# x1 stored into the output, and the normalised tiles added to it by accumulating DMAs

## The chip, the cores and the metric

The kernel runs on one core of one Trainium2 chip, in float32. The metric is the device time of one execution in microseconds (us); the number quoted for a kernel is the median of several executions. Beside it stands one profiled execution, whose trace gives every duration below. PE is the matrix engine, DVE the vector engine, ACT the scalar engine, POOL is GpSimd, and SP only issues DMAs. DMAs issued by SP or ACT have their descriptors made in hardware (the queues q1 and q10 of the trace), those issued by POOL in software (queue q0).

## The reference, cut to what matters

The input x has shape (2, 1024, 64, 64). Layer 0 is a bottleneck with a deformable 3x3 convolution: 1x1 convolution to 256 channels, offsets from a 3x3 convolution, bilinear gathers at nine taps, 1x1 convolution back to 1024 channels, residual and relu. Its result is called x1 here. Layer 1 projects x1 three times to 512 channels, forms per-image sums of the products, a polynomial y of one projection t, and then

```
z   = einsum('oc,bchw->bohw', Wz, y)             # 1024 channels
mu  = mean(z over c, h, w);  var = mean((z - mu)**2)
zn  = (z - mu) * rsqrt(var + eps) * gn_w + gn_b  # per channel: z * FA + FB
out = zn + x1                                     # x1 is the result of layer 0
```

The mean and the variance are over all channels and pixels of one image, so no tile of z can be finished until the last tile of its image has been computed. The change concerns the last two lines alone.

## The kernel before, in words

The pixels of both images are cut into 16 chunks of 512 pixels (ALLC = 16, eight per image). All matrix products use three float32r multiplications (high times high, high times low, low times high) in `product`, L196. The program is one static list of instructions for each engine, ordered by hand with semaphores.

The stages follow one another: the convolutions of layer 0, stored into DRAM tables, the gathers from those tables (POOL, then ACT and DVE), and beside the gathers the expansion and the three projections, one chunk c at a time. For each chunk the expansion gives x1 in the SBUF tile XF. ACT stores XF to DRAM in two halves of 1 MB (`store_x1`, L782), into internal tensors d["x1"][n] of shape [128, 8, 512]. XF is reused by the next chunk once the store has landed (`load_xf`, L497). The projection t is stored in d["t"].

Then comes the z stage, L1649 on PE: for each chunk zc it makes KIN = 8 tiles of 128 channels by 512 pixels, 128 tiles in all, which are numbered i = 8 zc + k. Tiles 0 to 63 belong to image 0 and 64 to 127 to image 1 (ZT = 64). The second operand of a chunk is made from t: POOL loads it into TB (L655 to L658), once the chunk before has used TB (`yl_done`), ACT scales it (`y_scale`), DVE multiplies (`y_square`), ACT and DVE split it (`y_high`, `y_low`).

For each tile i, ACT copies the PSUM bank to the SBUF tile Z[i % 71] (`z_evict`, L987; ZRING = 71), and DVE takes its statistics (`stats`, L1388). Six PSUM banks are used in turn, so PE can be at most six tiles ahead of `z_evict`. `z_evict(i)` for i of 71 and more waits until the output of tile i - 71 has left (L992). In the loops of ACT (L1003) and DVE (L1429) the instructions stand in a fixed order: for k = 6 of a chunk, `y_high` and `y_low` of the next chunk come ahead of `z_evict(i)` and `stats(i)`.

Image 0 is finished beside the z stage of image 1, by the schedule `adds_by`, L160: first one tile for each tile of image 1, later three for each two. A tile is finished in three steps. DVE computes z * FA + x1 (`add_x1`, L1417), ACT adds FB (`fin`, L999), and SP issues the store of 256 KB (`store_out`, L556), with at most NOUT = 8 stores in flight. The tile of x1 is loaded back from d["x1"] by SP: for image 0 in pieces of 256 KB into the four buffers XS, which share a queue with the stores (L569 to L574). For image 1 it is loaded in pieces of 512 KB into 16 buffers XT, each of which holds two tiles; all 16 loads are issued as their buffers come free near the end of the z stage (L575 to L583), the other 16 follow between the stores (L584 to L588).

After the last tile of image 1, `fin_mean(1)` and `fin_scale(1)` make FA and FB, and then the 64 tiles of image 1 are finished with PE idle. This last part is called the tail below.

Of the kernel before, what the change touches and what calls it, by code (L numbers as in the profile page):

```python
# [156 lines left out]
def sums_due(k):  # L157

    return [p for p in range(PAIRS) for e in [next(i for i, n in enumerate(ENDS) if n >= TAPS * p + TAPS)] if e + (2 if e < len(F_ENDS) - 2 else 1) == k]
def adds_by(x):  # L160

    return max(0, min(64, max(x - 3, 3 * (x - 5) // 2)))
# [28 lines left out]
def at_least(eng, sem, value):  # L191
    if value > 0:
        eng.wait_ge(sem, value)
# [29 lines left out]
def program(nc, d):  # L223
# [68 lines left out]
    WZH, WZL = m.put("wzh", [128, KIN, KCP, 128], f32r, at=R1), m.put("wzl", [128, KIN, KCP, 128], f32r, at=G_AT)  # L292
    XB = [m.put(f"xb{i}", [128, 2, NPX], at=G_AT + 16 * KB + 4 * KB * i) for i in range(2)]
    XS = [m.put(f"xs{i}", [128, NPX], at=G_AT + 16 * KB + 2 * KB * i) for i in range(4)]
    TB = m.put("tb", [128, KCP, NPX], at=A_AT)
# [6 lines left out]


    early = [z_at[57], z_at[59], z_at[61], A_AT, A_AT + 4 * KB, R5 + 32 * KB]
    XT = XB + [m.put(f"xt{i}", [128, 2, NPX], at=at) for i, at in enumerate(early + [at + 4 * KB * i for i in range(4) for at in (R1, G_AT)])]

# [19 lines left out]
    def sem(name):  # L326
        used.append(nc.alloc_semaphore(name))
        return used[-1]

    def sems(name, n):  # L330
        return [sem(f"{name}{i}") for i in range(n)]
# [29 lines left out]
    mu_done, var_done, fin_chain, fstd_done, fin_ready = sem("mu_done"), sem("var_done"), sem("fin_chain"), sem("fstd_done"), sem("fin_ready")  # L361
    xs_in, xb_in, sum_done, o_done, out_done = sems("xs_in", len(XS)), sems("xb_in", len(XT)), sem("sum_done"), sem("o_done"), sems("out_done", NOUT)

# [41 lines left out]

    def x1_slot(j):
        return (j - ZT // 2) % len(XT)

    def x1_before(j):

        return max((i + 1 for i in range(ZT // 2, j) if x1_slot(i) == x1_slot(j)), default=ZT // 2)

    def x1_count(j):
        return sum(1 for i in range(ZT // 2, j + 1) if x1_slot(i) == x1_slot(j))

# [14 lines left out]
    with nc.Block() as block:  # L430

        @block.sync
        def _(sp):
# [73 lines left out]
            for s in range(ALLC + 1):  # L507
# [15 lines left out]
                if s > 4 and s % 4 == 3:  # L523
                    table((s - 7) // 4)


            def load_acl(p):
# [6 lines left out]
            for c in range(ALLC):  # L534
                n = c + 1
                if n < ALLC:
                    if n > 1:
                        load_acl(2 * n)
                    for h in range(2):
                        load_xf(n, h)  # L540
                    if n > 1:
                        load_acl(2 * n + 1)
                else:
                    for w in range(2 + GROUPS, 6 + GROUPS):
                        stage(w)

            def load_xs(i):
                at_least(sp, sum_done, i - len(XS) + 1)
                sp.dma_start(XS[i % len(XS)][:], d["x1"][i // KIN][:, i % KIN, :]).then_inc(xs_in[i % len(XS)], 16)

            def load_x1(j):
                slot = x1_slot(j)
                sp.wait_ge(sum_done, 2 * x1_before(j))
                sp.dma_start(XT[slot][:], d["x1"][j // 4][:, 2 * (j % 4):2 * (j % 4) + 2, :]).then_inc(xb_in[slot], 16)

            def store_out(i):  # L556
                n, k = i // KIN % CHUNKS, i % KIN
                sp.wait_ge(o_done, i + 1)
                at_least(sp, out_done[i % NOUT], 16 * (i // NOUT))
                sp.dma_start(out_v[i // (KIN * CHUNKS)][:, k, n * NPX:(n + 1) * NPX], Z[i % ZRING][:]).then_inc(out_done[i % NOUT], 16)  # L560

            def all_out(n):
                for i in range(n - NOUT, n):
                    sp.wait_ge(out_done[i % NOUT], 16 * (i // NOUT + 1))

            for h in range(2):
                sp.wait_ge(x1_out[h], 16 * ALLC)

            for i in range(len(XS)):  # L569
                load_xs(i)  # L570
            for i in range(ZT):
                if i + len(XS) < ZT:
                    load_xs(i + len(XS))
                store_out(i)  # L574
            for j in range(len(XT)):  # L575
                if j == len(XB):
                    all_out(ZT)
                if j == len(XB) + 3:
                    sp.wait_ge(yl_done, KCP * ALLC)
                if j >= len(XB) + len(early):  # L580

                    sp.wait_ge(z_done, IMGS * ZT - KIN + 2 * ((j - len(XB) - len(early)) // 2) + 2)
                load_x1(ZT // 2 + j)  # L583
            for i in range(ZT, IMGS * ZT):  # L584
                store_out(i)
                j = i // 2 + len(XT)
                if i % 2 and j < ZT:
                    load_x1(j)  # L588
            all_out(IMGS * ZT)

        @block.gpsimd
        def _(pool):
# [59 lines left out]

            pool.wait_ge(fold_done, PAIRS)
            pool.wait_ge(g_used[0], UNITS)
            for zc in range(ALLC):  # L655
                pool.wait_ge(t_out, 16 * KCP * (zc + 1))
                at_least(pool, yl_done, KCP * zc)
                pool.dma_start(TB[:], d["t"][zc]).then_inc(t_in, 16)  # L658

        @block.scalar  # L660
        def _(act):
# [120 lines left out]
            def store_x1(n, h):  # L782
                act.wait_ge(x1_done, KIN * n + 4 * h + 4)
                act.dma_start(d["x1"][n][:, 4 * h:4 * h + 4, :], XF[:, 4 * h:4 * h + 4, :]).then_inc(x1_out[h], 16)

# [213 lines left out]
            def fin(i):  # L999
                act.wait_ge(sum_done, i + 1)  # L1000
                nc.scalar.activation(Z[i % ZRING][:], Z[i % ZRING][:], ACT.Identity, bias=FB[i // ZT][:, i % KIN:i % KIN + 1]).then_inc(o_done, 1)  # L1001

            for i in range(IMGS * ZT):  # L1003
                zc, k = divmod(i, KIN)
                if zc + 1 < ALLC and k == KIN - 2:
                    for kk in range(KCP):
                        y_high(zc + 1, kk)
                z_evict(i)
                if zc + 1 < ALLC and 2 <= k < 2 + KCP:
                    y_scale(zc + 1, k - 2)  # L1010
                if i == ZT + 3:
                    fin_std(0)

                for j in range(adds_by(i - ZT - 2), adds_by(i - ZT - 1)):
                    fin(j)
# [5 lines left out]
        def _(v):  # L1021
# [383 lines left out]
            def fin_scale(img):  # L1405
                f = FIN[img]
                v.wait_ge(fstd_done, img + 1)
                nc.vector.reciprocal(f[:, 5:6], f[:, 4:5]).then_inc(fin_chain, 1)
                v.wait_ge(fin_chain, 6 * img + 4)
                nc.vector.tensor_scalar(FA[img][:], GN[:, 0, :], f[:, 5:6], None, ALU.mult).then_inc(fin_chain, 1)  # L1410
                v.wait_ge(fin_chain, 6 * img + 5)
                nc.vector.tensor_scalar(FB[img][:], FA[img][:], f[:, 2:3], None, ALU.mult).then_inc(fin_chain, 1)
                v.wait_ge(fin_chain, 6 * img + 6)
                nc.vector.tensor_tensor(FB[img][:], GN[:, 1, :], FB[img][:], ALU.subtract).then_inc(fin_ready, 1)
                v.wait_ge(fin_ready, img + 1)

            def add_x1(i):  # L1417
                j, k = i // 2, i % KIN
                if i < ZT:
                    v.wait_ge(xs_in[i % len(XS)], 16 * (i // len(XS) + 1))  # L1420
                    x1 = XS[i % len(XS)][:]
                else:
                    v.wait_ge(xb_in[x1_slot(j)], 16 * x1_count(j))
                    x1 = XT[x1_slot(j)][:, i % 2, :]
                nc.vector.scalar_tensor_tensor(out=Z[i % ZRING][:], in0=Z[i % ZRING][:], scalar=FA[i // ZT][:, k:k + 1], in1=x1,  # L1425
                                               op0=ALU.mult, op1=ALU.add).then_inc(sum_done, 1)

            v.wait_ge(cst_in, 48)
            for i in range(IMGS * ZT):  # L1429
# [6 lines left out]
                if i == ZT:  # L1436
                    fin_mean(0)
                for j in range(adds_by(i - ZT - 1), adds_by(i - ZT)):
                    add_x1(j)
                stats(i)  # L1440
# [5 lines left out]
            fin_scale(1)  # L1446
            for i in range(ZT, IMGS * ZT):
                add_x1(i)

# [229 lines left out]
def build(nc, d):  # L1679
    def dram(name, shape):  # L1680
        return nc.dram_tensor(name, shape, fp32, kind="Internal").ap()
# [4 lines left out]
    d["acc"] = [dram(f"acc{p}", [128, 2, CMID]) for p in range(PAIRS)]  # L1686
    d["x1"] = [dram(f"x1_{n}", [128, KIN, NPX]) for n in range(ALLC)]
    d["t"] = [dram(f"t{n}", [128, KCP, NPX]) for n in range(ALLC)]
# [52 lines left out]
```

## Time and profile before

| | |
|---|---|
| Median of the timed runs | 2368.64 us (2366.94 to 2370.11, 3 runs) |
| Profiled execution | 2367.01 us, span of its trace 2365.2 us |
| PE busy | 2244.2 us, 95% of the span |
| DVE, ACT, POOL busy | 67%, 53%, 32% of the span |
| DMA | 684.76 MB, mean 290 GB/s |
| z stage | from about 1928 to 2289 us |
| Tail | 2289 to 2365 us |

The span is the time from the first to the last instruction of the trace; the execution's own time is 1.8 us longer. The page cuts the span into 40 slices and gives the busy share of each engine in tenths. PEclk is the granted clock of PE in tenths of full speed. "GB/s" counts each transferred byte once. In a wait, the name behind the arrow is what released the waiting engine.

### The profile page before, as it was taken

To read this page: it belongs to the slowest core of one execution; us is meant where nothing else is said; L and a number is where in the kernel's file an instruction comes from. 1 tells how busy PE (TensorE), PEld (TensorE's weight loads), DVE (VectorE), ACT (ScalarE), POOL (GpSimd) and SP (SyncE) were. 2 spreads that over 40 slices of the span, in tenths; PEclk is the share of its full clock that TensorE was granted. 3 is DMA by queue.
4 is the path that set the end of the run, shared out by engine and by line. 5 is a ranking of instruction groups with operands and counts; after the bars stand their busy time and mean duration, and the time that the engine had idled before them with its cause. 6 is when DMAs were issued, how large, how long until landed. Compare 5 with 4: busy or idle time off the path is not lost.

```text
span 2365.2 us, 29898 instructions
## 1 busy us (share of the span) xinstructions
PE 2244.2 (95%) x10252; PEld 1858.0 (79%) x10252; DVE 1574.1 (67%) x3177; ACT 1247.4 (53%) x2432; POOL 762.4 (32%) x706
## 2 busy tenths in 40 slices
PE   8999999989979999999999999999999999999970
PEld 6888888877868788888888888888888878887750
DVE  4213227658477888898889888988884324557855
ACT  6444444433455565566566566565552324446745
POOL 0100012324223564465467666766560000000000
PEclk9999999999989999999999999999999999999985
DMA  9998989999998998998889899999993111118869
GB/s 311 316 314 275 314 292 397 405 400 387 363 366 290 316 343 322 329 345 321 318 319 346 305 331 327 337 322 322 325 334 112 57 51 54 54 49 286 310 228 389
DMA packets 299040, 684.76 MB, mean 290 GB/s; under 512 B 28136, under 2 KB 102632, under 8 KB 292744
## 3 DMA queue, kind: packets, MB, share of 16 engines
q0 software_dynamic: 88048, 322.81, 38.3%
q1 hardware_dynamic: 175848, 266.26, 31.6%
q10 hardware_dynamic: 34992, 93.78, 10.6%
q8 instruction: 81, 1.33, 0.2%
q14 instruction: 71, 0.58, 0.1%
HBM read 443.86 MB, written 238.88 MB: 289 GB/s over the span
## 4 chain that ended last, share of the span: by engine, by line
PE 82%; DMA 7%; DVE 6%; ACT 2%; issue 1%; SPq 1%; POOL 0%; ACTq 0%; DVEq 0%; POOLq 0%
PE bank L197 22%; PE bank L199 22%; PE bank L198 22%; PE bank L1481 4%; PE bank L1482 4%; PE bank L1483 4%; DMA g<-vwide,tbl 2%; PE bank L1499 2%; DMA xs<-x 2%; DMA vwide<-vb 1%; DVE a L1055 1%; DMA out<-z 1%; DVE z L1425 1%; ACT z L1001 1%; PE bank L1525 1%
## 5 line engine op out<-in xcount | busy, mean ns | idle before, releaser
L643 POOL DMA_INDIRECT g<-vwide,tbl x512 | 577.3, 1128 | 634.2 <-DVE a L1039 329.9
L197 PE MATMUL bank<-x1h,wlh 128*128 128x512 f32 x1536 | 603.7, 393 | 9.1 <-DVE x1l L1314 9.1
L199 PE MATMUL bank<-x1h,wll 128*128 128x512 f32 x1536 | 600.9, 391 | 0.0
L198 PE MATMUL bank<-x1l,wlh 128*128 128x512 f32 x1536 | 600.4, 391 | 0.0
L670 ACT ACTIVATE g<-g,tbl 128x256 f32<-128x256 f32 x1008 | 426.9, 498 | 252.0 <-DMA g<-vwide,tbl 167.0
L1055 DVE SCALAR_TENSOR_TENSOR a<-g,tbl,a 128x256 f32<-128x256 f32 x1224 | 528.5, 479 | 42.2 <-DMA g<-vwide,tbl 41.3
L197 PEld LDWEIGHTS bank<-x1h,wlh 128*128 128x128 f32 x1536 | 289.3, 188 | 69.9 <-issue 9.3
L199 PEld LDWEIGHTS bank<-x1h,wll 128*128 128x128 f32 x1536 | 289.1, 188 | 62.4
L198 PEld LDWEIGHTS bank<-x1l,wlh 128*128 128x128 f32 x1536 | 289.3, 188 | 61.0
L754 ACT ACTIVATE vb<-bank 128x512 f32<-128x512 f32 (+1 forms) x320 | 173.2, 554 | 220.4 <-PE bank L1483 148.2
L1481 PE MATMUL bank<-w2h,o1h 128*128 128x512 f32 (+1 forms) x640 | 238.9, 373 | 8.3 <-ACT vb L754 8.3
L1482 PE MATMUL bank<-w2l,o1h 128*128 128x512 f32 (+1 forms) x640 | 237.4, 371 | 0.0
L1483 PE MATMUL bank<-w2h,o1l 128*128 128x512 f32 (+1 forms) x640 | 237.0, 370 | 0.0
L1107 DVE TENSOR_TENSOR xl<-xin,xh 128x1024 fp32r<-128x1024 f32 x64 | 78.1, 1225 | 210.9 <-ACT xh L726 210.9
L197 PE MATMUL bank<-yh,wzh 128*128 128x512 f32 x512 | 203.8, 398 | 5.1 <-DVE yl L1346 3.9
L199 PE MATMUL bank<-yh,wzl 128*128 128x512 f32 x512 | 202.7, 396 | 0.0
L198 PE MATMUL bank<-yl,wzh 128*128 128x512 f32 x512 | 202.3, 395 | 0.0
L647 POOL DMA_INDIRECT g<-vone,tbl x128 | 149.4, 1167 | 41.7 <-issue 35.0
L658 POOL DMA_DIRECT2D tb<-t x16 | 8.7, 541 | 473.3 <-DVE yl L1346 447.5
L1390 DVE BATCH_NORM_STATS2 zst<-z 128x6 f32<-128x512 f32 x128 | 87.4, 691 | 105.8 <-ACT z L993 105.6
L1314 DVE TENSOR_TENSOR x1l<-xf,x1h 128x512 fp32r<-128x512 f32 x128 | 84.0, 690 | 108.1 <-ACT x1h L884 108.1
L1036 DVE TENSOR_TENSOR a<-a,g 128x512 f32<-128x512 f32 x224 | 153.7, 686 | 2.8 <-ACT g L670 2.8
(150 smaller groups left out, 3278.8 us busy)
## 6 DMA issues: line engine op xcount, KB each, us to landing
vwide<-vb SPq DMA_DIRECT2D x256, 256.0 KB, 5.4
vwide<-vb SPq DMA_DIRECT2D x112, 512.0 KB, 4.5
xf<-in_x SPq DMA_DIRECT2D x32, 1024.0 KB, 7.5
x<-xf ACTq DMA_DIRECT2D x32, 1024.0 KB, 6.9
out<-z SPq DMA_DIRECT2D x128, 256.0 KB, 5.0
xin<-in_x ACTq DMA_DIRECT2D x54, 512.0 KB, 5.5
t<-ts ACTq DMA_DIRECT2D x64, 256.0 KB, 6.1
tb<-t POOLq DMA_DIRECT2D x16, 1024.0 KB, 5.6
```

The source lines that it names most:

```text
L197: nc.tensor.matmul(out, wh, xh, start=first, stop=False)
L198: nc.tensor.matmul(out, wh, xl, start=False, stop=False)
L199: return nc.tensor.matmul(out, wl, xh, start=False, stop=last)
L643: pool.indirect_dma_start(slot[:].rearrange("p a c -> p (a c)"), None, d["vwide"][img], bass.IndirectOffsetOnAxis(ap=at[:, i, tap(u), 0:1] ...
L647: pool.indirect_dma_start(slot[:, 2 * y:2 * y + 2, :].rearrange("p a c -> p (a c)"), None, d["vone"][img], bass.IndirectOffsetOnAxis(ap=at ...
L670: ins = nc.scalar.activation(slot[:, c, :], slot[:, c, :], ACT.Copy, scale=TBL[p % 3][:, 1, tap(u), w:w + 1])
L754: nc.scalar.activation(VB[g % NVB][:, 0:n, a, :], RING[count % 4][:, 0:n * CMID].rearrange("p (t c) -> p t c", c=CMID), ACT.Copy).then_inc ...
L1036: nc.vector.tensor_tensor(acc, acc, slot[:, 0:2 * CMID], ALU.add).then_inc(half_done, 1)
L1055: ins = nc.vector.scalar_tensor_tensor(out=acc, in0=slot[:, c, :], scalar=scale, in1=acc, op0=ALU.mult, op1=ALU.add)
L1481: nc.tensor.matmul(out, oh, W2H[:, k, lo:hi], start=k == 0, stop=False)
L1482: nc.tensor.matmul(out, oh, W2L[:, k, lo:hi], start=False, stop=False)
L1483: last = nc.tensor.matmul(out, ol, W2H[:, k, lo:hi], start=False, stop=k == KMID - 1)
```

## The change

x1 is no longer kept in an internal tensor: `store_x1` writes it to the output itself. The add in DVE and all loads of x1 go. ACT applies scale and bias in one instruction, and POOL issues a DMA that reads the tile in SBUF, adds it to what the output holds in DRAM and writes the sum there. The loads of TB move from POOL's queue to SP's. The schedule keeps its numbers (`adds_by` is now named `scaled_by`), as do ZRING and NOUT.

```diff
# SP
+def load_t(zc):
+    sp.wait_ge(t_out, 16 * KCP * (zc + 1))
+    at_least(sp, yl_done, KCP * zc)
+    sp.dma_start(TB[:], d["t"][zc]).then_inc(t_in, 16)
...
# SP, last chunk of the projections
+    sp.wait_ge(fold_done, PAIRS)
+    sp.wait_ge(g_used[0], UNITS)
+    load_t(0)
     for w in range(2 + GROUPS, 6 + GROUPS):
         stage(w)
...
+for zc in range(1, ALLC):
+    load_t(zc)
-# load_xs, load_x1, store_out, all_out and their loops (L547 to L589)
...
 # POOL, in place of the TB loads of L653 to L658
+def add_out(i):
+    n, k = i // KIN % CHUNKS, i % KIN
+    pool.wait_ge(o_done, i + 1)
+    at_least(pool, out_done[i % NOUT], 16 * (i // NOUT))
+    pool.dma_start(out_v[i // (KIN * CHUNKS)][:, k, n * NPX:(n + 1) * NPX], Z[i % ZRING][:], accum_op=ALU.add).then_inc(out_done[i % NOUT], 16)
+for h in range(2):
+    pool.wait_ge(x1_out[h], 16 * ALLC)
+for i in range(IMGS * ZT):
+    add_out(i)
+for i in range(IMGS * ZT - NOUT, IMGS * ZT):
+    pool.wait_ge(out_done[i % NOUT], 16 * (i // NOUT + 1))
...
# ACT
 def store_x1(n, h):
     act.wait_ge(x1_done, KIN * n + 4 * h + 4)
-    act.dma_start(d["x1"][n][:, 4 * h:4 * h + 4, :], XF[:, 4 * h:4 * h + 4, :]).then_inc(x1_out[h], 16)
+    dst = out_v[n // CHUNKS][:, 4 * h:4 * h + 4, n % CHUNKS * NPX:(n % CHUNKS + 1) * NPX]
+    act.dma_start(dst, XF[:, 4 * h:4 * h + 4, :]).then_inc(x1_out[h], 16)
 def fin(i):
-    act.wait_ge(sum_done, i + 1)
-    nc.scalar.activation(Z[i % ZRING][:], Z[i % ZRING][:], ACT.Identity, bias=FB[i // ZT][:, i % KIN:i % KIN + 1]).then_inc(o_done, 1)
+    if i % ZT == 0:
+        act.wait_ge(fin_ready, i // ZT + 1)
+    k = i % KIN
+    act.wait_ge(stat_done, i + 1)
+    nc.scalar.activation(Z[i % ZRING][:], Z[i % ZRING][:], ACT.Identity, bias=FB[i // ZT][:, k:k + 1], scale=FA[i // ZT][:, k:k + 1]).then_inc(o_done, 1)
...
 # DVE
-def add_x1(i):
-    ...
-    nc.vector.scalar_tensor_tensor(out=Z[i % ZRING][:], in0=Z[i % ZRING][:], scalar=FA[i // ZT][:, k:k + 1], in1=x1, op0=ALU.mult, op1=ALU.add).then_inc(sum_done, 1)
```

A DMA that accumulates is issued from POOL; the plain stores and loads around it came from SP.

## Rows read from the trace of the kernel before

**Rows 1.** The page: span, and the chain that ended last by engine.

```profile
span 2365.2 us, 29898 instructions
...
PE 82%; DMA 7%; DVE 6%; ACT 2%; issue 1%; SPq 1%; POOL 0%; ACTq 0%; DVEq 0%; POOLq 0%
```

**Rows 2.** Chain of waits, tail: start us, us, what.

```profile
2288.85 0.25 PE bank L199
...
2296.39 0.76 DVE z L1425
2297.17 14.96 ACT z L1001 x23
...
2331.67 10.91 DMA xt<-x
```

**Rows 3.** Stages (us): engines busy, granted clock, DMA share, GB/s.

```profile
2110.00:2290.00 180.00, 175.90 (x747) 140.59 (x746) 121.67 (x191) 112.98 (x184) 3.23 (x6) 0.99 0.75 259
...
2312.00:2345.00 33.00, 0.00 (x0) 0.00 (x0) 27.32 (x41) 27.93 (x42) 0.00 (x0) 0.50 1.04 412
```

**Rows 4.** DMAs of the tail, 2296 to 2366 us: count, KB, median us to landing.

```profile
DMA packets 11521, 25.18 MB, mean 360 GB/s; under 512 B 1280, under 2 KB 1280, under 8 KB 11520
out<-z SPq DMA_DIRECT2D x64, 256.0 KB, 6.7
xt<-x SPq DMA_DIRECT2D x14, 512.0 KB, 10.5
```

**Rows 5.** SP's first two stores of the tail: start us, us.

```profile
2297.92 1.00 SPq L560 DMA_DIRECT2D out<-z  x2
```

**Rows 6.** Loads of TB on POOL (16 in all): start, length, idle before.

```profile
1791.66 0.57 POOL L658 DMA_DIRECT2D tb<-t  x1 [25.80 <-issue]
...
1950.20 0.54 POOL L658 DMA_DIRECT2D tb<-t  x1 [61.60 <-DVE yl L1346]
...
2106.51 0.54 POOL L658 DMA_DIRECT2D tb<-t  x1 [21.80 <-DVE yl L1346]
...
2247.27 0.54 POOL L658 DMA_DIRECT2D tb<-t  x1 [22.60 <-DVE yl L1346]
```

**Rows 7.** Waits in the z stage, 1930 to 2290 us: total, times, longest.

```profile
DVE z L1425 <- DMA xs<-x: 21.7, 15, 4.3
ACT z L993 <- DMA out<-z: 8.1, 4, 4.8
```

**Rows 8.** ACT at the ring's first waits, in order of time.

```profile
2138.10 0.60 ACT L993 ACTIVATE z<-bank 128x512 f32<-128x512 f32 x1 [4.83 <-DMA out<-z]
...
2148.37 2.55 ACT L930 ACTIVATE yh<-tb,coef 128x512 fp32r<-128x512 f32 x4
```

**Rows 9.** DMAs issued from 2105 to 2160 us.

```profile
xs<-x SPq DMA_DIRECT2D x16, 256.0 KB, 3.7
out<-z SPq DMA_DIRECT2D x16, 256.0 KB, 3.3
```

**Rows 10.** ACT instructions with and without a scale from a tile: ns min/median/max.

```profile
L918 ACT ACTIVATE ub<-tb,coef x64: 803/806/818, 1880.9 to 2262.4; 128x512 f32<-128x512 f32 x64
L1001 ACT ACTIVATE z<-z,fb x128: 707/721/726, 2122.8 to 2344.1; 128x512 f32<-128x512 f32 x128
```

**Rows 11.** POOL's DMA instructions by line: busy us, mean ns, idle before.

```profile
L643 POOL DMA_INDIRECT g<-vwide,tbl x512 | 577.3, 1128 | 634.2 <-DVE a L1039 329.9 <-DVE a L1055 168.7 <-issue 106.4
L603 POOL DMA_DIRECT2D vwide<-ao x6 | 3.4, 576 | 74.5 <-ACT o1f L736 74.5
```

**Rows 12.** The page, DMA issues: loads and stores of XF.

```profile
xf<-in_x SPq DMA_DIRECT2D x32, 1024.0 KB, 7.5
x<-xf ACTq DMA_DIRECT2D x32, 1024.0 KB, 6.9
```

**Rows 13.** SP's queue as the projections end, in order of time.

```profile
1792.67 105.90 SPq L468 DMA_DIRECT2D stage<-in_wz  x4
```

More of the change, by code:

```diff
@@ L159, in sums_due, with scaled_by @@
     return [p for p in range(PAIRS) for e in [next(i for i, n in enumerate(ENDS) if n >= TAPS * p + TAPS)] if e + (2 if e < len(F_ENDS) - 2 else 1) == k]
-def adds_by(x):
+def scaled_by(x):
     return max(0, min(64, max(x - 3, 3 * (x - 5) // 2)))
@@ L292, in program @@
     WZH, WZL = m.put("wzh", [128, KIN, KCP, 128], f32r, at=R1), m.put("wzl", [128, KIN, KCP, 128], f32r, at=G_AT)
-    XB = [m.put(f"xb{i}", [128, 2, NPX], at=G_AT + 16 * KB + 4 * KB * i) for i in range(2)]
-    XS = [m.put(f"xs{i}", [128, NPX], at=G_AT + 16 * KB + 2 * KB * i) for i in range(4)]
     TB = m.put("tb", [128, KCP, NPX], at=A_AT)
@@ L301, in program @@
     ZST = m.put("zst", [128, CHUNKS * KIN, 6], at=STAGE_AT[0] + 2 * KB)
-    early = [z_at[57], z_at[59], z_at[61], A_AT, A_AT + 4 * KB, R5 + 32 * KB]
-    XT = XB + [m.put(f"xt{i}", [128, 2, NPX], at=at) for i, at in enumerate(early + [at + 4 * KB * i for i in range(4) for at in (R1, G_AT)])]
     BANK = [nc.alloc_psum_tensor(f"bank{i}", [128, NPX], fp32) for i in range(8)]
@@ L361, in program @@
     mu_done, var_done, fin_chain, fstd_done, fin_ready = sem("mu_done"), sem("var_done"), sem("fin_chain"), sem("fstd_done"), sem("fin_ready")
-    xs_in, xb_in, sum_done, o_done, out_done = sems("xs_in", len(XS)), sems("xb_in", len(XT)), sem("sum_done"), sem("o_done"), sems("out_done", NOUT)
+    o_done, out_done = sem("o_done"), sems("out_done", NOUT)
     x_v = d["x"].rearrange("i (k p) n -> i p k n", p=128)
@@ L404, in stage_user @@
         return max((i for i in range(w) if stage_slot(i) == stage_slot(w)), default=None)
[L406 to L414, printed above, removed]
     def weight_view(w, w3, wl, wz):
@@ L543, in _ @@
                 else:
+                    sp.wait_ge(fold_done, PAIRS)
+                    sp.wait_ge(g_used[0], UNITS)
+                    load_t(0)
                     for w in range(2 + GROUPS, 6 + GROUPS):
                         stage(w)
[L547 to L589, printed above, removed]
+            for zc in range(1, ALLC):
+                load_t(zc)
         @block.gpsimd
@@ L650, in _ @@
                     load_tbl(p + 2)
[L653 to L658, printed above, removed]
+            def add_out(i):
[9 more added lines that the diff above has]
+                pool.wait_ge(out_done[i % NOUT], 16 * (i // NOUT + 1))
         @block.scalar
@@ L1012, in _ @@
                     fin_std(0)
-                for j in range(adds_by(i - ZT - 2), adds_by(i - ZT - 1)):
+                for j in range(scaled_by(i - ZT - 2), scaled_by(i - ZT - 1)):
                     fin(j)
@@ L1414, in fin_scale @@
                 nc.vector.tensor_tensor(FB[img][:], GN[:, 1, :], FB[img][:], ALU.subtract).then_inc(fin_ready, 1)
-                v.wait_ge(fin_ready, img + 1)
-            def add_x1(i):
[L1418 to L1426, printed above, removed]
             v.wait_ge(cst_in, 48)
@@ L1437, in _ @@
                     fin_mean(0)
-                for j in range(adds_by(i - ZT - 1), adds_by(i - ZT)):
-                    add_x1(j)
                 stats(i)
@@ L1446, in _ @@
             fin_scale(1)
-            for i in range(ZT, IMGS * ZT):
-                add_x1(i)
         @block.tensor
@@ L1686, in build @@
     d["acc"] = [dram(f"acc{p}", [128, 2, CMID]) for p in range(PAIRS)]
-    d["x1"] = [dram(f"x1_{n}", [128, KIN, NPX]) for n in range(ALLC)]
     d["t"] = [dram(f"t{n}", [128, KCP, NPX]) for n in range(ALLC)]
```

## The prediction, made before the changed kernel was run

> **What bounds the kernel now.** I read the chain of waits first: 82% of it is PE [rows 1], so an instruction on another engine counts only where PE waits for it, and after PE has ended. Two places are left where the change can act: the z stage of image 1, and the tail. In the chain the last product ends at 2289.1, the coefficients are ready at 2296.39, and from there to 2365.2 the chain is made of ACT's `fin` and of DMAs [rows 2]. The stages by window tell which of the two is the limit: from 2312 to 2345 the DMA engines are full, share 1.04 at 412 GB/s, while DVE and ACT are at 27 of 33 us [rows 3]. So the tail is bound by DMA. Its 25.18 MB are 64 stores of 256 KB (16.8 MB) and 16 loads of 512 KB (8.4 MB) [rows 4]: half of image 1's x1 was loaded before the tail began. At 412 GB/s, 25.18 MB take 61.1 us. From the first store's issue at 2297.92 [rows 5] to the end at 2365.2 there are 67.3, so 6.2 us are start, landing of the last store, and uneven filling.
>
> The z stage of image 1 is not quite PE-bound. The loads of TB come once a chunk: seven chunks from 1950.20 to 2106.51 are 22.33 us each, six from 2106.51 to 2247.27 are 23.46 each [rows 6]. So 6.8 us are lost. Some 0.45 are the small products of mean and variance. About 6.4 us come from DVE and ACT being late with the next second operand: DVE waits 21.7 us for loads of x1 and ACT 8.1 us for stores to leave the ring of Z [rows 7], and `y_low` and `y_high` stand behind those waits in program order.
>
> **The change part by part.**
>
> *Tail, the transfers.* Removed are 16 loads of 512 KB, added is, for each of 64 tiles, a read of what DRAM holds. In the row of the tail loads and stores share one budget of 412 GB/s, each byte counted once [rows 3]; 256 KB are 0.636 us of it. The trace has no accumulating DMA. The lower bound of its price is that of a plain store, 0.636 us a tile, if the second read is free beside the write. The nearest row on the other side is the pair that it replaces, a load and a store of the tile, 2 x 0.636 = 1.27 us, because two operands must be read by the same 16 engines. I take 1.27. The upper bound is latency: with at most 8 in flight, a DMA that lands L us after issue gives one tile in L / 8. In the loaded tail a load of 512 KB lands in 10.5 us and a store in 6.7 [rows 4]; one after the other 17.2, so 2.15 us a tile. Against before, 1.27 x 64 = 81.4 us stand where 61.1 stood: **+20.3 us**. Put differently: an accumulate cannot read x1 ahead of time, as the XT buffers did for half of the image.
>
> The Trainium skill, "Collectives: The Full Stack", section "The bandwidth ceiling: the fold count and why AG ≠ RS ≠ AR", says that an add in the DMA costs no cycles of its own, but reads two sources through the same read ring, and gives the measured ratio to a plain copy as 1.93. No run here shows it yet. By it a tile would cost 1.93 x 0.636 = 1.23 us (an estimate from that page) and the tail's transfers 78.6 us; by a store's price they would cost 40.7.
>
> *Tail, the engines.* DVE's add ahead of the first `fin` goes: 0.78 us earlier [rows 2]. ACT now has a scale from a tile; the nearest row with one takes 806 ns against 721 [rows 10], so 0.085 more each, and at the pitch of the tail (14.96 us for 23, 0.65 [rows 2]) 0.735 each, 47 us for 64: hidden under 81. POOL issues in place of SP; a direct DMA keeps it 0.58 us and an indirect one 1.13 [rows 11], against SP's 0.5 (1.00 for two) [rows 5]. 64 of them are 37 to 72 us, also hidden under 81. Only the last issue and its latency are seen: +0.2 at most, left in the 6.2. If transfers cost a store's price, ACT becomes the limit.
>
> *z stage of image 1, what goes.* DVE loses 64 adds and its waits on x1. If nothing took their place all 6.4 us would come back. The DMA work there is 64 loads and 64 stores before and 64 accumulates after, equal at my price; the share of 0.75 [rows 3] has room.
>
> *z stage, what is late next.* The ring. `z_evict(71 + j)` needs tile j out, and for j of 0 to 7 tile j is finished only two evictions earlier. So each pair of evictions costs one landing L plus about 2.2 us for ACT's own instructions and the issue. Before, ACT waited for tile 2 until 2138.10, and was ready for `y_high` at 2148.37 [rows 8], after 4.83 us of that wait [rows 7]. Tile 2 leaves beside a load of TB as it did; then `z_evict(77)` comes at 2138.5 + 2 (L + 2.2), and the first `y_low` of the next chunk 2.5 us later. PE wants it at 2106.51 + 22.33 x 2 + 0.45 = 2151.6. A load and a store land here in 3.7 and 3.3 us [rows 9]: L is between about 3.9 (one more read) and 7.0 (one after the other). With the middle, 5.5, the first `y_low` ends at 2156.4 and PE stands for 4.8. From tile 8 on the schedule gains three evictions for two, and the lag grows. So of 6.4 us about 1.6 come back, and I take **-1.5 us**. The ends: -6.4 if the ring does not hold, and for L of 7 to 8 a loss of 1.4 to 3.4. Behind the waiting `z_evict` stand `fin`, `y_scale` and `y_high`. Behind a waiting add on POOL stand only later adds.
>
> *TB on SP's queue.* `load_t(0)` comes ahead of the four loads of Wz. POOL issued it at 1791.66 and SP reached the Wz loads at 1792.67 [rows 6, 13]; its waits are over by then, so it adds about 0.4 us to a queue whose loads are spread over 106 us. `load_t(1)` now stands behind the last of them, at about 1898.6, and `y_scale` needs it after 1930. Later ones wait for `yl_done` as before. Zero.
>
> *`store_x1` in pieces of 2 KB.* The rows of the destination are 2 KB where they were 8. The load of XF has such rows and lands in 7.5 us against 6.9 for the store [rows 12]. XF is needed again one chunk of projections later; 0.6 us is hidden. Bounds: 0, and 0.6 x 16 = 10 if the cover were gone.
>
> *The sum.* The first `fin` starts at 2296.39 - 1.5 = 2294.9, and lasts 0.8. The first add is issued at 2295.7; then 81.4 + 6.2 + 0.2. The span ends at 2383.5, which is **+18.3**. The profiled execution was 2367.01 for a span of 2365.2, 1.8 more, and the median 2368.64 is 1.6 above it: 2383.5 + 3.4 = 2386.9, so 2387 us.
>
> **The rivals.**
>
> *Accumulates at a store's price (chance 0.17, faster).* The read of DRAM overlaps with the rest inside the engines, and the tail is no longer DMA-bound. For it: half of the tail's transfers could be fewer bytes, and reads and writes of a plain transfer do overlap. Against it: loads and stores together do not go above 412 [rows 3]. ACT then sets the tail: 2294.9 + 47.0 + 0.6 + 5 for the last landing = 2347.5, time 2351. It decides from the point at which a tile costs under (2365.2 - 2295.7 - 6.4) / 64 = 0.99 us. A price close to that gives no change (0.04).
>
> *Landing bound (0.15, much slower).* The add in DRAM waits for its reads before it writes, and 8 in flight do not cover that. From L = 10.2 us on (8 x 1.27) each tile costs L / 8. At 2.0 us the tail has 128 us of adds: 2295.7 + 128 + 6.4 = 2430.1, time 2433.5; at the bound of 2.15, 2443. Image 0 would then be late too: its tiles come at 1.5 a tile of PE's, one in 1.86 us (22.33 / 8 / 1.5). For it: nothing in the rows shows such DMAs to be pipelined. Against: loads and stores are.
>
> *The ring holds PE (0.10).* L of 8 us already in the z stage: the first `y_low` would be ready at 2138.5 + 2 x 10.2 + 2.5 = 2161.4, PE stands 9.8 us where 6.4 were lost, so 3.4 worse than before and 4.9 worse than forecast: 2392.
>
> **How the numbers follow.** The forecast, two reads' price, has 0.54, in its own range of 2374 to 2410 (1.15 to 1.6 us a tile); the rivals have 0.17, 0.15 and 0.10, no change 0.04. A measurement of this kernel tells 0.2%, 4.7 us, from no change. The cases that end slower hold 0.79, those that end faster 0.17. The range goes from 2362 (0.88 us a tile) to 2430 (1.94 us), and leaves out most of the cheap case and the end of the landing-bound one.
>
> **What would show each step.** In the profile after: the tail's 64 adds at one in 1.27 us, with POOL's queue q0 full and 262 KB / 1.27 us = 206 GB/s if each add is counted once, 412 if twice; ACT and POOL with gaps between tiles. The load of TB at 2247 us up to 1.5 us earlier. ACT's waits for `out` in `z_evict`, four times before, longer around tile 73 to 79; DVE's waits for xs gone. `fin` near 0.8 us alone. Nothing moved before 1930 us. The prediction is wrong if a tile costs under 1 us or over 1.6, or if PE's last product moves by more than 5 us either way.

## The result, and the profile after

The changed kernel takes 2396.09 us (median of 6 runs, 2392.45 to 2397.86) against 2367.84 of the kernel before in all its runs up to then (6, 2364.03 to 2370.24). The ratio is 1.0117, with a 95% interval of 1.0104 to 1.0130: slower by 25 to 31 us. The forecast was 2387 us, slower, range 2362 to 2430.

The page of the changed kernel, answering to [rows 1] and [rows 12]:

```profile
span 2393.5 us, 29661 instructions
...
PE 85%; DMA 4%; DVE 4%; ACT 3%; issue 2%; POOL 2%; SPq 1%; ACTq 0%; DVEq 0%; POOLq 0%
...
xf<-in_x SPq DMA_DIRECT2D x32, 1024.0 KB, 7.1
out<-xf ACTq DMA_DIRECT2D x32, 1024.0 KB, 6.8
out<-z POOLq DMA_DIRECT2D x128, 256.0 KB, 8.4
```

The store of x1 in rows of 2 KB lands as it did in rows of 8 (6.8 us, 6.9 before). What ends the kernel is now POOL's queue. The chain of waits of the changed kernel in the tail (start us, us, what), answering to [rows 2]:

```profile
2302.10 37.45 ACT z L968 x53
...
2365.99 0.79 POOL out L614
2367.27 0.80 POOL out L614
2368.55 0.80 POOL out L614
```

One issue follows another in 1.28 us, although one takes POOL 0.80 and ACT has finished the last tile at 2347. So it waits for something else: a place among the 8 in flight, and with it the DMA engines. Their state in the same stretch of the tail as in [rows 3] (the last three values are the granted clock, the DMA share and the GB/s), and the DMAs of the whole tail as in [rows 4] (packets and bytes; count, KB, median us to landing):

```profile
2312.00:2345.00 33.00, 0.00 (x0) 0.00 (x0) 0.00 (x0) 33.00 (x48) 21.78 (x26) 0.50 1.13 204
```

```profile
DMA packets 9217, 16.79 MB, mean 179 GB/s; under 512 B 1024, under 2 KB 1024, under 8 KB 9216
...
out<-z POOLq DMA_DIRECT2D x64, 256.0 KB, 9.7
```

The engines are as full as before (1.13 against 1.04) and move 204 GB/s where they moved 412. The bytes are counted once for each accumulate (16.79 MB for 64 tiles of 262144 B), and 262144 B / 204 GB/s is 1.28 us a tile.

The z stage did not get shorter. The waits of the changed kernel from 1936 to 2296 us (total, times, longest), answering to [rows 7], and ACT at the ring's first waits, answering to [rows 8]:

```profile
ACT z L957 <- DMA out<-z: 14.4, 7, 5.8
...
PE bank L197 <- DVE yl L1312: 5.3, 1, 5.3
```

```profile
2142.03 0.60 ACT L957 ACTIVATE z<-bank 128x512 f32<-128x512 f32 x1 [5.80 <-DMA out<-z]
...
2147.55 0.60 ACT L957 ACTIVATE z<-bank 128x512 f32<-128x512 f32 x1 [2.95 <-DMA out<-z]
...
2158.55 2.55 ACT L894 ACTIVATE yh<-tb,coef 128x512 fp32r<-128x512 f32 x4
```

DVE's waits for x1 are gone. In their place `z_evict` waits 14.4 us for accumulates (8.1 for stores before), `y_high` comes behind it at 2158.55, and PE stands once, for 5.3 us. Then its clock is down for some products. The timeline of PE in the changed kernel there (start us, us of one product) and the window of the same stretch, the granted clock being its third value from the end:

```profile
2160.19 0.77 PE L197 MATMUL bank<-yh,wzh 128*128 128x512 f32 x1 [5.28 <-DVE yl L1312]
2160.76 0.63 PE L198 MATMUL bank<-yl,wzh 128*128 128x512 f32 x1
2161.18 0.63 PE L199 MATMUL bank<-yh,wzl 128*128 128x512 f32 x1
...
2163.19 0.40 PE L198 MATMUL bank<-yl,wzh 128*128 128x512 f32 x1
2163.43 0.39 PE L199 MATMUL bank<-yh,wzl 128*128 128x512 f32 x1
```

```profile
2160.00:2170.00 10.00, 9.81 (x37) 7.92 (x38) 4.03 (x7) 6.30 (x10) 4.32 (x5) 0.85 0.95 200
```

Products start 0.42 to 0.43 us apart at first, which is 1.2 GHz, and 0.23 to 0.24 apart from 2163.19 on, which is 2.4.

To see where the time went, I split every trace into four parts. "Entry" is the start of the first eviction of z, "z stage" is from there to the start of the last eviction, "finish" from there to the first issue of image 1's output, "tail" from that issue to the end of the span. In us:

| kernel | entry | z stage | finish | tail |
|---|---|---|---|---|
| before, three traces | 1930.4, 1933.1, 1932.1 | 359.4, 356.8, 356.7 | 8.1, 8.1, 7.7 | 67.3, 67.3, 67.6 |
| changed, two traces | 1935.9, 1934.1 | 359.8, 361.3 | 7.5, 7.7 | 90.3, 90.3 |
| difference of the means | +3.1 | +2.9 | -0.4 | +22.9 |

The differences add up to 28.5 us. The second and third traces of before and the second of the changed kernel are runs of this study.

### The profile page after: what moved, and what is told of

Its sections match the earlier page's. It is cut to its first block, busy times and chain, and to the rows that moved or that the text cites. A ratio compares the mean times of both kernels' runs of the same rounds, so it can differ in the third digit from the quotient of the medians.

```text
span 2393.5 us, 29661 instructions
## 1 busy us (share of the span) xinstructions
PE 2250.2 (94%) x10252; PEld 1863.5 (78%) x10252; DVE 1493.6 (62%) x3049; ACT 1256.6 (52%) x2432; POOL 863.9 (36%) x818
## 4 chain that ended last, share of the span: by engine, by line
PE 85%; DMA 4%; DVE 4%; ACT 3%; issue 2%; POOL 2%; SPq 1%; ACTq 0%; DVEq 0%; POOLq 0%
PE bank L197 23%; PE bank L199 23%; PE bank L198 23%; PE bank L1432 5%; PE bank L1433 5%; PE bank L1434 4%; ACT z L968 2%; PE bank L1450 2%; DMA g<-vwide,tbl 2%; DVE a L1021 1%; POOL out L614 1%; DMA vwide<-vb 1%; DMA out<-z 1%; DMA xin<-in_x 1%; PE bank L1476 1%
## 5 line engine op out<-in xcount | busy, mean ns | idle before, releaser
L614 POOL DMA_DIRECT2D out<-z x128 | 110.0, 930 | 499.4 <-issue 374.7
L1002 DVE TENSOR_TENSOR a<-a,g 128x512 f32<-128x512 f32 x224 | 153.7, 686 | 5.4 <-ACT g L633 5.4
L1005 DVE TENSOR_TENSOR a<-a,g 128x512 f32<-128x512 f32 x224 | 154.0, 687 | 0.0
```

What stands on the lines that cost most here:

```text
L1002: nc.vector.tensor_tensor(acc, acc, slot[:, 0:2 * CMID], ALU.add).then_inc(half_done, 1)
L1005: nc.vector.tensor_tensor(acc, acc, slot[:, 2 * CMID:4 * CMID], ALU.add).then_inc(g_used[1], 1)
```

## The experiments

My theory: an accumulate occupies the DMA engines for two reads, and the tail is full of them. The rivals: POOL's software queue is slow; the landing of 8 in flight is the limit; the adding itself costs. A second theory concerns the z stage: the ring of Z, freed too late at its start, takes what the removed loads give. Where a diff is cut, `...` stands for what is left out. A time below is the median where a kernel ran several times; a ratio is that to the kernel before, with its 95% interval.

**The accumulate taken off.**

```diff
-    pool.dma_start(out_v[...][...], Z[i % ZRING][:], accum_op=ALU.add)
+    pool.dma_start(out_v[...][...], Z[i % ZRING][:])
```

> The changed kernel with the accumulate taken off: POOL's 128 DMAs store the scaled tiles plainly over x1, so the add of x1 is left out. If the price of 1.28 us a tile in the tail is the second read, the tail is no longer bound by DMA (0.64 us a tile) but by ACT at 0.71 a tile: from the first issue to the end some 51 us instead of 90.3, and a time near 2357, about 39 under the changed kernel. If it is POOL's software queue that costs (descriptors, landing), the tail stays near 90 us and the time near 2396.

Measured: 2354.11 us, ratio 0.9951 (0.9936 to 0.9967), tail 54.7 us. The same stretch of its tail, the columns as in [rows 3], and POOL's instruction in both kernels (ns min/median/max), first this one, then the changed kernel:

```profile
2312.00:2340.00 28.00, 0.00 (x0) 0.00 (x0) 0.00 (x0) 28.00 (x40) 20.56 (x40) 0.50 0.98 351
```

```profile
L614 POOL DMA_DIRECT2D out<-z x128: 539/539/594, 2128.9 to 2341.4; - x128
```

```profile
L614 POOL DMA_DIRECT2D out<-z x128: 842/855/2248, 2130.9 to 2380.1; - x128
```

ACT is now busy without a gap, 40 tiles in 28 us, 0.70 each, and POOL has issued as many. 64 of them are 44.8 us; the other 9.9 of the tail, 4 more than I had allowed, are start and end. So POOL's queue carries a store every 0.70 us, at 351 GB/s; with a share of 0.98 the DMA engines are nearly full too. It is the accumulate that costs, not the queue. An accumulate also takes POOL 0.855 us to issue where a plain store takes 0.539.

The z stage is 354.4 us here, against 359.8 and 361.3 with accumulates. From 2112 to 2160 us a plain store lands in 2.4 us (median of 13), an accumulate of the changed kernel in 4.6 (of 10), and PE stands 1.1 us instead of 5.3.

**Two plain transfers in place of one accumulate.**

```diff
+    # SP, in the tail, for each tile of image 1
+    sp.wait_ge(o_done, ZT + i + 1)
+    at_least(sp, junk_in[i % NOUT], 16 * (i // NOUT))
+    sp.dma_start(JUNK[i % NOUT][:], x_v[0][:, i % KIN, ...]).then_inc(junk_in[i % NOUT], 16)
...
-    pool.dma_start(..., Z[i % ZRING][:], accum_op=ALU.add)      # POOL, image 1
+    pool.dma_start(..., Z[i % ZRING][:])
```

> As the changed kernel, but in the tail each of image 1's 64 adds is replaced by a plain store from POOL and, beside it, a plain load of 256 KB of x by SP into one of 8 spare buffers, which nobody reads; the add of x1 for image 1 is left out. Two reads per tile through the same engines, no arithmetic. If an accumulate costs its two reads and nothing more, the tail keeps 1.27 to 1.28 us a tile and the time is 2396 within 3. If an accumulate costs something of its own beyond the reads, the pair is cheaper: below 1.2 us a tile, 2390 or less. If it hid one of the reads, the pair is dearer, above 1.35 us and over 2400.

Measured: 2394.40 us, ratio 1.0118 (1.0099 to 1.0137), tail 88.1 us. The stretch of its tail:

```profile
2312.00:2345.00 33.00, 0.00 (x0) 0.00 (x0) 0.00 (x0) 33.00 (x48) 17.38 (x33) 0.50 1.04 413
```

Now the bytes of both reads are counted, and they are 413 GB/s: 2 x 262144 B in 1.27 us a tile, against 1.28 for the accumulate. Its tail is 2.2 us shorter, but nearly all of that lies behind the last byte: the DMA engines carry nothing in the last 2.1 us of its span and in the last 4.0 of the changed kernel's. So the pair and the accumulate cost the same within 0.02 us a tile, as they should if an accumulate costs its two reads. One thing this run does not separate: the pair also writes twice, the accumulate once, so a price of the adding that just makes up for the missing write is not excluded.

**Sixteen in flight.**

```diff
-NOUT = 8
+NOUT = 16
```

> The changed kernel with 16 accumulates in flight instead of 8 (NOUT). If the DMA engines are full in the tail, as their share of 1.12 says, a tile still costs 1.28 us there, only the landing of each doubles to about 20 us, and the tail from first issue to end stays 90 us within 2. If the tail were bound by landing with 8 in flight, it would fall towards ACT's 0.71 a tile, to some 55 us.

Measured, in one execution: 2390.84 us, tail 91.4. The tail from 2310 to 2360 us, first the window and then its DMAs (count, KB, median us to landing):

```profile
2310.00:2360.00 50.00, 0.00 (x0) 0.00 (x0) 0.00 (x0) 31.56 (x45) 39.56 (x46) 0.50 1.13 204
```

```profile
out<-z POOLq DMA_DIRECT2D x46, 256.0 KB, 20.0
```

The landing went from 9.7 to 20.0 us and the rate stayed at 204 GB/s. So the landing time is a queue in front of full engines and not what limits them: the landing-bound rival falls. Its entry into the z stage was 1929.8 and its z stage 360.2.

**Two tiles of image 0 for each tile of image 1.**

```diff
-    return max(0, min(64, max(x - 3, 3 * (x - 5) // 2)))
+    return max(0, min(64, 2 * (x - 3)))
```

> The changed kernel with image 0 finished two tiles for each tile of image 1 from the first (2 * (x - 3) in place of the slower start). If the landing of the first accumulates holds the ring of Z and through it PE, which stood 5.3 us at the second chunk, the lag now grows by one each eviction and most of it goes: z stage 4 to 5 us shorter, time near 2391. The rival is that ACT, with two scalings, an eviction and a y_scale in each 2.8 us, is late itself: then nothing is gained or up to 5 us are lost.

Measured: 2390.80 us, ratio 1.0103 (1.0088 to 1.0118), z stage 355.8, tail 89.7. PE stood 2.5 us instead of 5.3 and did not lose its clock (granted 1.00 from 2150 to 2170 us). The intervals of this ratio and of the changed kernel's overlap; the trace shows the gain in the z stage, 4.0 us against the first trace of the changed kernel and 5.5 against the second, as expected. Its first wait for the ring remains.

**Four more slots in the ring.**

```diff
-ZRING = 71
+ZRING = 75
...
-z_at += [...]
+z_at += [...] + [G_AT + 16 * KB + 2 * KB * i for i in range(4)]
```

> The changed kernel with four more slots in the ring of Z (ZRING 75, in the 8 KB that the loads of x1 left free), schedule as it is. If the ring's first waits are what PE stood for, they go altogether: first to last eviction of the z stage 354 to 355 us instead of 359.8, tail unchanged, time about 2391. If accumulates disturb the z stage in another way (TB landing late, ACT or DVE behind), it stays at 358 to 360.

Measured: 2385.88 us, ratio 1.0080 (1.0066 to 1.0094), z stage 353.1, tail 89.9. Its waits in the z stage:

```profile
ACT z L957 <- PE bank L199: 125.9, 72, 5.7
...
ACT yh L894 <- PE bank L199: 29.0, 54, 0.7
```

There is no wait for `out` at all, nor of PE for `y_low`, and the z stage is 6.7 us under the first trace of the changed kernel and 8.2 under the second. I had expected 5; what came on top is what the stall costs in clock (worked out below). So I take 353.1 us as the stage undisturbed, and the ring theory holds.

**x1 stored into the output, all else as before.**

```diff
-    act.dma_start(d["x1"][n][:, 4 * h:4 * h + 4, :], XF[:, 4 * h:4 * h + 4, :])
+    act.dma_start(out_v[n // CHUNKS][:, 4 * h:4 * h + 4, ...], XF[:, 4 * h:4 * h + 4, :])
```

The loads `load_xs` and `load_x1` read from the same place.

> The kernel before with one thing changed: x1 is stored into the output in rows of 2 KB and loaded back from there; adds, plain stores and schedule as before. In the changed kernel's trace everything before the z stage came 5.5 us later than before, 2.1 of it ahead of the first store of x1. If the place of x1 costs the rest, this kernel is 3 to 5 us slower than before (about 2372) and its z stage starts 3 us or more later. If that shift is a difference between two executions, this kernel is within 1.5 us of before (2368) on the median.

Measured: 2369.37 us, ratio 1.0004 (0.9994 to 1.0014), entry 1934.5, z stage 358.0, tail 67.6. No cost is shown: the interval reaches from 1.4 us faster to 3.3 us slower.

**The kernel before and the changed kernel again, for their traces.**

> The kernel before once more, for a second trace. Its first trace entered the z stage at 1930.4 us, the changed kernel's at 1935.9, and four kernels with x1 stored in the output at 1933.5 to 1937.4. If this is a difference between executions, this trace enters anywhere from 1930 to 1937. If the place of x1 costs it, again at 1930 to 1931.

> The kernel before a third time, for its trace: entry into the z stage between 1930 and 1937 if executions vary, 1930 to 1933 if the place of x1 costs some 2 us; first to last eviction 356 to 360; first issue to end 67 to 68.

> The changed kernel once more, for a second trace. So far the z stage was entered at 1930.4 and 1933.1 us in two traces of before, and at 1929.8 to 1937.4 in eight traces of kernels that store x1 in the output. If that is variation between executions, this one may be anywhere in 1929 to 1938; first eviction to last again 359 to 361, first issue to end again 90 within 1.

Measured: see the table above. The times were 2367.08, 2365.84 and 2395.38 us. Entries were 1930.4 to 1933.1 in three traces of before, and 1929.8 to 1937.4 in ten traces of kernels that store x1 (the two hybrids below only image 0's) in the output, with means of 1931.9 and 1933.7. The extremes of the second group hold the first. The expectation that executions vary is borne out; whether 1 to 2 us belong to the place of x1 stays open.

**Image 0 by accumulates, image 1 as before.**

```diff
 # POOL: for i in range(ZT)
+    pool.dma_start(out_v[0][:, k, n * NPX:(n + 1) * NPX], Z[i % ZRING][:], accum_op=ALU.add)
 # ACT
+    dst = out_v[0][...] if n < CHUNKS else d["x1"][n][...]
 # SP and DVE: XT loads, add_x1 and plain stores for i in range(ZT, IMGS * ZT) only
 # schedule: 2 * (x - 3), ring of 71
```

> Image 0 as in the changed kernel (x1 in the output, accumulates from POOL, now two tiles for each tile of image 1), image 1 as in the kernel before (x1 in its own tensor, 16 loads ahead of the tail, add in DVE, plain stores from SP). If the whole loss of the change is the tail's unprefetched second read, and image 0's accumulates are hidden beside PE, the tail is that of before (67 us from first issue to end) and the z stage is 3 to 4 us shorter than before: 2363 to 2365 against 2367. If accumulates hurt the z stage as such, it is not faster than before, 2368 to 2375.

Measured: 2368.53 us, ratio 1.0004 (0.9995 to 1.0014), z stage 357.7, tail 67.0. The tail is back at 67 us, which shows that all of the 22.9 us lie in how image 1 is finished. The time missed the expected 2363 to 2365 and lies where I had put it for accumulates that hurt the z stage. The z stage missed the 3 to 4 us expected: PE still stood 3.0 us for `y_low` and lost its clock after it (granted 0.83 from 2150 to 2160 us), and the 359.4 us against which I had reckoned were the slowest of before's three traces; the other two have 356.8 and 356.7.

**The hybrid with a ring of 75.** The schedule is the first one again. The four new slots lie where the buffers XB were; these two move to slots 53 to 56 of the ring, which image 0 has left when they are loaded.

```diff
-ZRING = 71
+ZRING = 75
-XB = [...]
+XB = []
-early = [z_at[57], z_at[59], z_at[61], A_AT, A_AT + 4 * KB, R5 + 32 * KB]
+early = [z_at[53], z_at[55], z_at[57], z_at[59], z_at[61], A_AT, A_AT + 4 * KB, R5 + 32 * KB]
```

> The hybrid (image 0 by accumulates, image 1 as in the kernel before) with the first schedule again (3 tiles for 2) and with a ring of 75: the four added slots lie where the first two x1 buffers of image 1 lay, and these move to slots of the ring that image 0 has left by then, so 16 pair loads still come ahead of the tail. With 75 slots the changed kernel showed no wait for the ring and 353.1 us from first to last eviction. If the two gains add up, 353 to 354 here and a tail of 67 us from first issue to end: 3 to 6 us under before, 2361 to 2364. If the preloads, which now wait for the last of image 0, come too late, the tail grows by up to 5 us and nothing is left of it.

Measured: 2362.70 us (12 runs), ratio to before 0.9987, interval 0.9978 to 0.9996: faster than both kernels, by 1 to 5 us. The z stage is 353.0, and the tail 67.6. Its waits in the z stage and the DMAs of its tail:

```profile
ACT z L995 <- PE bank L199: 125.9, 72, 5.7
...
ACT yh L932 <- PE bank L199: 29.0, 54, 0.7
```

```profile
out<-z SPq DMA_DIRECT2D x64, 256.0 KB, 6.7
xt<-x SPq DMA_DIRECT2D x16, 512.0 KB, 9.1
```

No wait of ACT for `out` is left, so with a ring that is long enough the accumulates of image 0 do not hold the z stage. The preloads come no later than before: again 16 loads of 512 KB are left for the tail.

## Why the prediction was right, and where it was not

**Sign and main term.** The forecast was +18.3 us of span; the means of the traces differ by 28.5, and the ratio of the times gives 25 to 31. The sign and the main cause, the DMA-bound tail, were right, the size was at two thirds. Of the missing 10 us 4.4 lie in the z stage, 3.1 ahead of it and some 2.5 in the tail.

**Price of an accumulate: right.** 1.27 us a tile was taken, 1.28 measured, between the bounds of 0.64 and 2.15. The reasoning, that two operands pass the same engines, is borne out by the pair of plain transfers (1.27), with the open end on the writes named there. The Trainium skill, "Collectives: The Full Stack", section "The bandwidth ceiling: the fold count and why AG ≠ RS ≠ AR", gives the two source reads as the cause and a ratio of 1.93, measured between two collectives of four ranks. The trace agrees within 4%: the ratio here is 1.28 / 0.636 = 2.01.

**The rest of the tail: 2.0 us too small.** 6.2 + 0.2 us were left for start and end; 90.3 - 64 x 1.28 = 8.4 were measured. The last accumulate is issued at 2380.10 in the changed kernel's first trace and lands some 9.7 us later, but the span ends 13.4 us after the issue. The difference lies behind the last byte: the DMA engines carry nothing from 2389.5 to the end at 2393.5, 4.0 us, where in the kernel before they carry nothing from 2363.0 to 2365.2, 2.2 us. With plain stores from POOL it is 4.7 us (2346.0 to 2350.7), so it does not come from the adding; what fills it is open.

**POOL and ACT hidden: right.** ACT took 0.71 us a tile in the tail (37.45 / 53) where 0.735 was estimated, POOL 0.855. Both lie under 1.28.

**z stage: wrong in sign.** Forecast -1.5 us, measured +2.9 between the means. The step that failed is "of 6.4 us about 1.6 come back", that is 6.4 us less 4.8 of the ring. All three of its sizes need a word.

First, the 6.4 us that the loads of x1 were said to cost were those of one trace; against the 353.1 of the undisturbed stage before loses 6.3, 3.7 and 3.6 in its three traces.

Second, the 4.8 us came near what PE stood, 5.3 and 5.5, but by luck: in the first trace two errors cancel. The two landings put at 5.5 us each were 3.8 and 4.1, so 3.0 less in all; everything else took 1.5 us more between `z_evict(73)` and the end of `y_low`; and PE ran out of products 1.9 us earlier than the sum had it (2151.6 in the time of the kernel before, where PE in fact ran out at 2149.5). With the range's low landing of 3.9 and nothing else changed the sum would have given 1.6 us. A landing of 7.0 us does stand at the head of this chain, beside the load of TB. I had put the ring as holding PE among the rivals with 0.10, for L of 8 us; it needed no such L.

Third, I priced the stall at its idle time. The changed kernel loses 6.7 and 8.2 in all, so 1.4 and 2.7 more than PE stood. That is the clock: after the stall seven products took 3.00 us (2160.19 to 2163.19) instead of 7 x 0.233 = 1.63 in the first trace, and 14 took 5.94 (2158.55 to 2164.49) instead of 3.26 in the second, 1.4 and 2.7 us more.

**The sign of being wrong.** The prediction called itself wrong if PE's last product moved by more than 5 us. It did: that product starts at 2295.30 and 2294.97 in the changed kernel and at 2289.39, 2289.44 and 2288.37 before, 6.1 us later in the means. So the account of everything ahead of the tail failed by its own measure, and the forecast of the whole holds because the tail outweighs it.

**Everything before the z stage: predicted at zero, +3.1 in the means.** This is not settled. In the first pair of traces the changed kernel was 2.1 us later already at the first load of XF (642.42 against 640.30), ahead of the first changed instruction; the other two traces of before have 642.52 and 643.36 there, so a part is difference between executions. The store of x1 in the output, alone, may cost up to 3.3 us by its interval.

**TB on SP, scale in ACT: right.** The first load of TB went out at 1798.22, the Wz loads right behind it at 1798.65, and no instruction waited for either longer than before (4.5 us for Wz against 8.9; for TB in the z stage none against 1.8).

**The rivals.** Price of a plain store: refuted by the changed kernel, and the experiment without the accumulate shows what it would have given, 2354 us where 2351 was forecast. Landing-bound: refuted by 16 in flight.

## What to carry to other kernels

A DMA that accumulates in DRAM saves an engine's add and its buffers, but its second read can't be moved: it falls where the result is written. Where a stage is bound by DMA and the operand could be loaded earlier, keep the load; use the accumulate where DMA has room, as for image 0 here (worth 1 to 5 us, and only with the longer ring). When a transfer that frees a ring gets slower, look at the schedule's closest point (here two evictions) and at the first instructions behind that wait, and price a stall of PE with what its clock may lose after it. Take more than one trace before a gain of a few us is read from idle time.

## What the hardware showed that I had not expected

- An accumulate of 256 KB took as long as two plain transfers of 256 KB: 1.28 us against 1.27.
- The time from issue to landing, in a full stage, follows the number in flight: 9.7 us with 8, 20.0 with 16, at the same 204 GB/s.
- An accumulate costs POOL 0.855 us to issue, a plain store of the same shape 0.539.
- After PE had stood for 5.3 and 5.5 us, the next 7 and 14 products took longer, nearly all of them at the distance of 1.2 GHz; after 3.0 us (the first hybrid) some did too; after 2.5 us (two tiles for one) none did. The length of the stand alone does not decide it, for in the first trace of before the clock fell behind one of only 2.0 us, from the fourth product on. The first product behind that stand, and the window, with the granted clock third from the end:

```profile
2174.92 0.47 PE L197 MATMUL bank<-yh,wzh 128*128 128x512 f32 x1 [1.98 <-DVE yl L1346]
```

```profile
2170.00:2180.00 10.00, 8.02 (x28) 6.15 (x27) 9.95 (x16) 6.75 (x11) 0.54 (x1) 0.83 0.68 217
```
